# The layers' first layer norm, shift, weights and rotation tables placed beside the last causal attention units

**Trace summary.** One profiled execution on the slowest core, in us unless ns is written; L12 is line 12 of the kernel. 1 busy time (PEld: TensorE's weight loads), 2 busy tenths in 40 slices (PEclk: granted clock), 3 DMA queues, 4 the chain that ended last, 5 costly groups with the idle time before them and its releaser, 6 DMA issues. The chain is left out here.

```text
span 3290.0 us, 73875 instructions
## 1 busy us (share of the span) xinstructions
PE 2842.4 (86%) x29085; PEld 1576.1 (48%) x29181; DVE 2679.5 (81%) x4028; ACT 2142.6 (65%) x3276; POOL 1372.2 (42%) x811
## 2 busy tenths in 40 slices
PE   3999888888888889859988998899899889988998
PEld 1233233332333333326754665566466646755664
DVE  4999888888478789459977997899699879978995
ACT  2377677676745656637766775677477657766774
POOL 0200432425224200056644663666366636645661
PEclk8699999999978989879999999999999999999999
DMA  3200001010000010011111111111011101111110
GB/s 108 66 2 2 1 7 30 8 30 1 23 16 2 16 22 2 20 57 40 34 48 33 34 34 41 40 34 47 28 40 40 54 21 40 34 48 33 34 40 20
DMA packets 62986, 101.11 MB, mean 31 GB/s; under 512 B 20450, under 2 KB 45216, under 8 KB 61472
## 3 DMA queue, kind: packets, MB, share of 16 engines
q1 hardware_dynamic: 62636, 96.26, 10.5%
HBM read 38.30 MB, written 7.34 MB: 14 GB/s over the span
## 5 line engine op out<-in xcount | busy, mean ns | idle before, releaser
L841 DVE TENSOR_REDUCE a_part<-ps 128x1 f32<-128x512 f32 (+3 forms) x1664 | 989.0, 653 | 213.0 <-PE ps L546 204.7
L821 ACT ACTIVATE a_Pb<-ps 128x1024 f32<-128x1024 f32 (+3 forms) x832 | 762.3, 973 | 378.4 <-PE ps L707 376.5
L1225 PE MATMUL ps<-l_w_qkv,l_XS 128*128 128x512 f32 x1152 | 562.5, 623 | 118.4 <-DVE l_qn L1600 81.3
L546 PE MATMUL ps<-a_KS,a_QS 48*128 48x512 bf16 (+3 forms) x1664 | 475.4, 400 | 85.1 <-DMA a_QS<-pieces 37.0
L1163 POOL TENSOR_TENSOR l_sine<-l_qn,l_tab 128x512 f32<-128x512 f32 x192 | 343.6, 1790 | 248.9 <-DVE l_qn L1600 241.1
L1187 POOL TENSOR_TENSOR l_weights<-l_weights,l_rcp 128x1024 f32<-128x1024 f32 x96 | 182.6, 1903 | 487.9 <-DVE l_rcp L1637 487.9
L1225 PEld LDWEIGHTS ps<-l_w_qkv,l_XS 128*128 128x128 f32 x1152 | 206.2, 193 | 348.0 <-issue 151.8
L1587 DVE TENSOR_REDUCE l_bounded<-l_square 128x8 f32<-128x512 f32 x384 | 252.3, 678 | 106.9 <-ACT l_square L1436 89.7
L707 PE MATMUL ps<-a_QS,a_KS 50*128 50x512 bf16 (+3 forms) x1664 | 284.6, 385 | 61.4 <-ACT a_gate_up L755 15.7
L546 PEld LDWEIGHTS ps<-a_KS,a_QS 48*128 48x128 bf16 x1664 | 123.2, 96 | 429.5 <-DVE a_part L841 340.3
L1436 ACT ACTIVATE l_square<-ps 128x512 f32<-128x512 f32 x384 | 228.5, 598 | 134.6 <-PE ps L1225 133.9
(11 more groups left out here) (217 smaller groups left out, 4583.2 us busy)
## 6 DMA issues: line engine op xcount, KB each, us to landing
l_V_earlier<-l_V SPq DMA_DIRECT2D x96, 384.0 KB, 3.5
l_V_earlier<-l_V SPq DMA_DIRECT2D x96, 128.0 KB, 3.4
l_w_qkv<-in_L_ffn_Wqkv_dram SPq DMA_DIRECT2D x6, 1536.0 KB, 8.3
a_QS<-pieces SPq DMA_DIRECT2D x96, 64.0 KB
a_KS<-pieces SPq DMA_DIRECT2D x60, 64.0 KB
pieces<-a_piece SPq DMA_DIRECT2D x6, 512.0 KB, 2.6
pieces<-a_work SPq DMA_DIRECT2D x12, 256.0 KB, 2.7
l_w_o<-in_L_ffn_Wo_dram SPq DMA_DIRECT2D x6, 512.0 KB, 4.6
```

What stands on the lines that cost most here:

```text
L546: mm = e.matmul(bank[:, 0:width], QS[rows, c, pair, qt * P:(qt + 1) * P], KS[A][rows, pair, b * CH:b * CH + width], start=not masked, stop ...
L821: e.activation(Pb[:, n % 2, 2 * p:2 * p + 2, lo:CH], ps[:, 2 * p:2 * p + 2, lo:CH], ACT.Exp)\
L841: e.tensor_reduce(part[:, u % 2, column(h, qt), b:b + 1], bank[:, 0:width], AX.X, ALU.max)\
L1225: e.matmul(ps[:, (V_BANK[T] if i == 2 else 0) + b, :], XS[:, T * P:(T + 1) * P], w_qkv[:, at:at + CH], start=True, stop=True).then_inc(s.v ...
```

**Timings so far.**

| | us |
|---|---|
| time, median of 3 (lowest to highest) | 3284.66 (3282.99 to 3294.11) |
| the profiled execution: its own time | 3291.8 |
| its span in the trace | 3290.0 |
| PE busy in the span | 2842.4 (86%) |
| DVE busy | 2679.5 (81%) |
| ACT busy | 2142.6 (65%) |
| POOL busy | 1372.2 (42%) |
| from the last add to x of the attentions to the first projection of the layers | 1390.85 to 1424.03 in the trace |

**Computes.**

```python
x = x + _L0_attn_ref(_layernorm(x), L0_attn_w_qkv, L0_attn_w_proj)
x = x + _L0_ffn_ref(_layernorm(x), L0_ffn_w_gate, L0_ffn_w_up, L0_ffn_w_down)
x = x + _L1_attn_ref(_layernorm(x), L1_attn_Wq, L1_attn_Wk, L1_attn_Wv, L1_attn_Wo)   # causal, 16 heads of 8
x = x + _L1_ffn_ref(_layernorm(x), ...)

def _L1_ffn_ref(x, ...):                      # DEPTH = 6, 16 heads of 64, window 32
    for i in range(DEPTH):
        x = attn_layer(shift_tokens(x), Wqkv[i], q_scale[i], k_scale[i], Wo[i]) + x
        x = ffn_layer(shift_tokens(x), ln_g[i], ln_b[i], W1[i], b1[i], W2[i], b2[i]) + x
    return x

def shift_tokens(t):                          # the second half of the features comes from the token before
    a, s = jnp.split(t, 2, -1)
    s = jnp.pad(s, ((0, 0), (1, 0), (0, 0)))[:, :-1]
    return jnp.concatenate([a, s], -1)

def attn_layer(x, Wqkv, qs, ksc, Wo):
    q, k, v = split(x @ Wqkv)
    q, k = l2norm(q) * qs, l2norm(k) * ksc
    q = q * cos * scale + rotate_half(q) * sin * scale      # tables are cos, sin, times scale and qs
    k = k * cos / scale + rotate_half(k) * sin / scale
    return local_attention(q, k, v) @ Wo
```

**Modification.** For chunks 0 to 2 the layer norm in front of the layers is made at fixed steps of the causal units (its sums on DVE, its two wide passes on POOL, the square, root and the copies out of PSUM on ACT, the four transposes on PE); for chunk 3 the same follows the last add to x, at the end of the same block. ACT writes X and both halves of XS from PSUM. The first layer's projection weights, its scales and the base tables are loaded by the SyncE queue beside a causal unit, into memory that the attention has done with, and POOL makes the tables there. The block that cleared semaphores and the layer norm block are gone. Their memsets stand at the head of POOL's work in the layers' block, reduced to the parts that are read before they are written.

```diff
+    EARLY = {c: max(first_step[unit_of_chunk(NC + c + 1)] + 4, step_of(NC - 1, 66)) + 16 * (c == 1) for c in range(NC - 1)}
+    EARLY_SQUARE, EARLY_SUM, EARLY_ROOT, EARLY_TURN = 3, 4, 5, 8
+    SETTLED = step_of(NC - 1, 62)
...
+        turn_table.setdefault(EARLY[c] + EARLY_TURN, []).append(("z", c, 0))
...
-        KS = [sb("KS", [P, H // 2, N], BF16), sb("KS1", [P, H // 2, N], BF16)]
+        KS = [t.stack, sb("KS1", [P, H // 2, N], BF16)]
...
-        work = sb("work", [P, 4 * FN])
+        work = t.early
...
+                def load_layer(after):
+                    e.wait_ge(s.pv_done, first_step[NU // 2])
+                    e.dma_start(t.base, a["c_base"]).then_inc(s.base, 16)
+                    e.wait_ge(s.stored, 48 * NC)
+                    e.dma_start(t.w_qkv, a["L1_ffn_Wqkv"][0]).then_inc(s.base, 16)
+                    e.dma_start(t.const, a["c_const"]).then_inc(s.base, 16)
+                    for i, name in enumerate(("L1_ffn_q_scale", "L1_ffn_k_scale")):
+                        v = a[name][0].rearrange("(o d) -> o d", o=1)
+                        e.dma_start(t.scales[:, 2 * i, :], v.partition_broadcast(P)).then_inc(s.w_tab, 16)
+                        e.dma_start(t.scales[:, 2 * i + 1, 0:ROT], v[:, ROT:LD].partition_broadcast(P)).then_inc(s.w_tab, 16)
+                        e.dma_start(t.scales[:, 2 * i + 1, ROT:LD], v[:, 0:ROT].partition_broadcast(P)).then_inc(s.w_tab, 16)
 
                 stack_keys(0, slice(0, 2))
                 stack_queries(0, stack_q[0])
@@ -433,6 +452,9 @@
                         load_tables(tables_after[u])
                     if u in stack_after:
                         stack_chunk(stack_after[u])
+                        if stack_after[u] == NC - 1:
+                            load_layer(u)
...
+                def tables():
+                    e.wait_ge(s.base, 48)
+                    e.wait_ge(s.w_tab, 96)
+                    for i in range(4):
+                        e.tensor_tensor(t.tab[:, i, :, :], t.base[:, i, :, :],
+                                        t.scales[:, i, :].unsqueeze(1).to_broadcast([P, NT, LD]), ALU.mult).then_inc(s.table, 1)
...
+                e.wait_ge(s.stored, 48 * NC)
+                e.memset(t.XS[:, 0:1], 0.0).then_inc(s.prepared, 1)
+                for c in range(NC):
+                    centre(2 * NC + c)
+                    normalise(2 * NC + c)
+                    if c == 0:
+                        tables()
+                e.wait_ge(s.table, 4)
...
+                def turn_early(bank, c):
+                    e.wait_ge(s.ln_p, 2 * (2 * NC + c) + 2)
+                    for i in range(TC):
+                        tr = e.transpose(ps[:, bank, i * P:(i + 1) * P], xn[:, i, :], t.ident[:, :])
+                    tr.then_inc(s.st_ready, 1)
...
+                turn_early(0, NC - 1)
...
+                def take_early(bank, c):
+                    e.wait_ge(s.prepared, 1)
+                    lo, hi = c * CH, (c + 1) * CH
+                    end = min(hi, N - 1)
+                    e.copy(t.X[:, lo:hi], ps[:, bank, :]).then_inc(s.shifted, 1)
+                    e.copy(t.XS[0:P // 2, lo:hi], ps[0:P // 2, bank, :]).then_inc(s.shifted, 1)
+                    e.copy(t.XS[P // 2:P, lo + 1:end + 1], ps[P // 2:P, bank, 0:end - lo]).then_inc(s.exp_done, 1)
...
+                        if c < NC - 1 and n == EARLY[c] + EARLY_SQUARE:
+                            square(2 * NC + c)
+                        if c < NC - 1 and n == EARLY[c] + EARLY_ROOT:
+                            inverse_root(2 * NC + c)
...
+                square(3 * NC - 1)
+                inverse_root(3 * NC - 1)
+                e.wait_ge(s.st_ready, len(place) + 1)
+                take_early(0, NC - 1)
...
+                        if c < NC - 1 and n == EARLY[c]:
+                            mean(2 * NC + c)
+                        if c < NC - 1 and n == EARLY[c] + EARLY_SUM:
+                            variance(2 * NC + c)
...
+                mean(3 * NC - 1)
+                variance(3 * NC - 1)
...
-                for signal in t.spent:
-                    e.sem_clear(signal)
-
-        with ExitStack() as c0:
-            s0 = semaphores(c0, nc, "l0_", "load xT x clear ln_v ln_a")
-            ln_vector, ln_scalar = layer_norm(nc, t, t.x[:, :, :], tiles(xn[:, :]), tiles(ln_square), s0, NT)
-            with nc.Block() as block:
-                @block.sync
-                def _(e):
-                    for dst, name in ((base[:, :, :, :], "c_base"), (mask_c[:, :, :], "c_mask_c"), (const[:, :], "c_const")):
-                        e.dma_start(dst, a[name]).then_inc(s0.load, 16)
-                    e.wait_ge(s0.load, 48)
-
-                @block.gpsimd
-                def _(e):
-                    e.memset(XS[:, :], 0.0).then_inc(s0.clear, 1)
-                    e.memset(qT[:, :, :, :, :, :], 0.0)
-                    e.memset(kT[:, :, :, :], 0.0)
-                    e.memset(wT[:, :, :, :], 0.0)
-                    e.memset(V[:, :, :], 0.0)
-                    e.memset(means[:, :], 1.0 / P)
-                    e.memset(bounded[:, :, :], NORM_MIN ** 2)
-
-                @block.tensor
-                def _(e):
-                    e.wait_ge(s0.ln_v, 7)
-                    for i in range(NT):
-                        e.transpose(ps[:, i // TC, (i % TC) * P:(i % TC + 1) * P], tiles(xn[:, :])[:, i, :], t.ident[:, :])\
-                            .then_inc(s0.xT, 1)
-
-                @block.scalar
-                def _(e):
-                    ln_scalar(e)
-
-                @block.vector
-                def _(e):
-                    ln_vector(e)
-                    e.wait_ge(s0.xT, NT)
-                    e.tensor_copy(X[:, :], flat2(ps[:, 0:4, :])).then_inc(s0.x, 1)
-                    e.wait_ge(s0.x, 1)
-                    e.wait_ge(s0.clear, 1)
-                    shift_tokens(e, XS, X, s0.x)
...
-                load_weights(0)
+                e.sem_inc(s.w_qkv, 16)
+                e.dma_start(mask_c[:, :, :], a["c_mask_c"]).then_inc(s.seen, 16)
+                load_out(0)
...
-                e.sem_inc(s.tab, START)
+                e.sem_inc(s.tab, START + 4)
+                e.sem_inc(s.w_tab, 96)
                 e.sem_inc(s.rotated, START)
+                e.memset(kT[:, 0, :, 0:WIN], 0.0).then_inc(s.clear, 1)
+                e.memset(V[:, 2, :], 0.0).then_inc(s.clear, 1)
+                e.memset(wT[:, :, :, :], 0.0).then_inc(s.clear, 1)
+                e.memset(means[:, :], 1.0 / P).then_inc(s.clear, 1)
+                e.memset(bounded[:, :, :], NORM_MIN ** 2).then_inc(s.clear, 1)
+                e.memset(qT[:, :, :, :, :, :], 0.0).then_inc(s.clear, 1)
...
-                begin(0)
+                for i in range(2):
+                    rotate(0, 0, i)
...
+        t.early = sbo("early", [P, 4 * FN])
+        t.stack = sbo("stack", [P, H // 2, N], BF16)
+        tables = t.stack[:, :, :].rearrange("p h n -> p (h n)").bitcast(F32)
+        t.base = tables[:, 0:4 * NT * LD].rearrange("p (i t d) -> p i t d", i=4, d=LD)
+        t.tab = tables[:, 4 * NT * LD:8 * NT * LD].rearrange("p (i t d) -> p i t d", i=4, d=LD)
+        t.XS = t.early[:, 0:N]
+        t.w_qkv = t.early[:, N:N + 3 * INNER]
+        t.scales = t.early[:, N + 3 * INNER:N + 3 * INNER + 4 * LD].rearrange("p (i d) -> p i d", i=4)
+        t.const = t.early[:, N + 3 * INNER + 4 * LD:N + 3 * INNER + 4 * LD + 4]
```

More of the change, by code:

```diff
@@ L92, in attention_inputs @@
         ln_vector, ln_scalar = layer_norm(nc, t, t.x[:, :, :], xn[:, :, :], sq[:, :, :], s, NT)
-        t.spent += list(s)
         with nc.Block() as block:
@@ L293, in attentions @@
             turn_table.setdefault(step_of(c, r), []).append(turn)
+    for c in range(NC - 1):
+        turn_table.setdefault(EARLY[c] + EARLY_TURN, []).append(("z", c, 0))
     turns_at = lambda n: turn_table.get(n, [])
@@ L303, in attentions @@
                        "mrow_even mrow_odd st_ready exp_done pv_done os_done onorm rcp oT clear w_load a_load tab stored "
-                       "stack1_0 stack1_1 stack1_2 stack1_3 ones1 ln_v ln_p ln_a q_v q_p up_p f_add rot_p wrot")
+                       "stack1_0 stack1_1 stack1_2 stack1_3 ones1 ln_v ln_p ln_a q_v q_p up_p f_add rot_p wrot "
+                       "base w_tab table shifted prepared")
         stack_k = [s.stack_k0, s.stack_k1]
@@ L345, in attentions @@
         rows = lambda k: P if k < KT - 1 else KL
+        chunk_at = lambda m: m // 2 if m < 2 * NC else m - 2 * NC
         x_chunk = lambda c: t.x[:, TC * c:TC * (c + 1), :]
@@ L459, in centre @@
                     e.wait_ge(s.ln_v, 4 * m + 2)
-                    e.tensor_tensor(xc[:, :, :], x_chunk(m // 2), stat[:, 1, :].unsqueeze(2).to_broadcast([P, TC, P]),
+                    e.tensor_tensor(xc[:, :, :], x_chunk(chunk_at(m)), stat[:, 1, :].unsqueeze(2).to_broadcast([P, TC, P]),
                                     ALU.add).then_inc(s.ln_p, 1)
@@ L675, in beside @@
```

(70 more changed lines are left out.)

**Outcome.** About level: a run takes 0.47% less time than it did.

The changed kernel takes 3272.72 us, median of 5 runs (3261.48 to 3275.27), against 3284.66 us before (3280.55 to 3294.11, 5 runs): 0.9953 of the time, 95% interval 0.9934 to 0.9972. By the medians 11.9 us are saved, by the ratio 15.5; the forecast was 23.7. One later set of runs of the same kernel gave 0.9958 (0.9943 to 0.9973), another 0.9965 (0.9952 to 0.9979).

What follows compares the result with a forecast made beforehand. It took a serial chain of 32.5 us between attention and layers, where nothing overlaps, as the bound on the changed stretch. Savings of 23 + 4 + 2 - 6 = 23 us gave 3261 us, range 3249 to 3273.

Steps and rivals of the forecast that it cites:

- The serial chain: Last add to x to the layers' first projection: 32.5 us shrink to 9.4 with only chunk 3 left, saving 23 us.
- The wait for the tables: Before the layers' first cosine: the 5.2 us wait goes, less perhaps 1 us for memsets, counted as 4 us saved.
- The clock: First four projections, 3.78 us: after a shorter pause PE may be granted its clock sooner, counted as 2 us saved.
- The early chunks: Chunks 0 to 2 beside causal units: DVE, ACT and PE work plus a bubble per borrowed score bank, 6 us cost.
- The loads: Loads of tables and weights beside a causal unit: they run alongside it and should cost nothing.
- the way in which it might fail: Causal units: steps stall and loads hold up row maxima; 12 us a chunk, 36 us back, about 3292 us; slower 0.02.

**Why the prediction was right in its direction and too large in its size.**

The kernel became faster, as forecast, and 3272.72 us lies in the range, 0.3 us inside its edge of 3273; but 23.7 us were forecast and 12 came (15.5 by the ratio of the runs). That it lies inside is luck: in two later sets of runs the same kernel took 3276.9 and 3278.35 us, where the kernel before took 3290.78 and 3288.76.

**The main cause.** The handover from attention to layers became 27.8 us shorter (74.95 to 47.11 us from the last copy of an attention output to the first row maxima of the layers). Part of this was given back in the causal units (the later 16 of the attention's 32 units, each one chunk of 512 queries and four heads), and more than the 6 us that were forecast; the first pair of traces, in which the changed kernel's is its shortest run, shows only 0.8 us of it. Timed twice more on one chip, the kernel was 14 and 10 us under the kernel before. The largest part that the forecast lacked is the place of the large loads: with the loads of tables and weights issued one unit later (and the tables made one chunk later to suit) the kernel was 8 to 9 us faster (median 3269.13 against 3278.35 us on the same chip; the intervals of the two ratios leave 0.4 to 16 us). In the two traces the 27th unit, whose PE waits for small loads still in flight, took 45.12 us with the large loads in the old place and 38.97 with the later ones; the kernel before took 38.22, without early work in that unit. Smaller parts are the clock (1.7 us) and the layer norm beside the units (about 2 us more than forecast), both below.

**The serial chain: right.** The forecast was 32.5 us down to 9.4 between the add to x and the first projection. From the end of the add to the projection it is now 9.47 us; start to start it went from 33.18 to 10.16 us, 23.0 saved.

**The wait for the tables: right.** 5.2 us were to go, less 1 for memsets. From the first projection to the first cosine it went from 12.57 to 7.04 us; the memsets cost nothing that can be seen.

**The clock: wrong.** 2 us were counted because PE would be at full clock sooner. The first four projections took 3.43 us instead of 3.78: the granted clock over them was 0.57, so for most of them PE was still at 1.2 GHz, as in the kernel before (0.50). In the last 10 us before them its only work was the transposes of one chunk, 1.12 us. Nor did the layers behind give anything back in the first pair of traces: 1832.87 us against 1829.72.

**The early chunks: right in kind, some 2 us too low.** 6 us were counted for making the layer norm of chunks 0 to 2 beside the causal units. The unit that holds the transposes of two of them took 47.98 us with them and 43.00 without, both at a granted clock of 0.96; the unit that holds the third's took 44.60 with and 41.08 without, at waits for DMA of 6.23 and 6.10 us and clocks of 0.81 and 0.84. That is about 8.4 us for the three, the difference of the waits taken off, and each chunk's transposes make PE wait 1.76 us for the last of ACT's three copies out of the borrowed score bank. With one copy instead of three the wait was 0.68 us and a unit with the transposes of one chunk 1.2 us shorter, 34.21 against 35.42. Leaving the three chunks out made the whole kernel 9.5 us faster by the medians, 8.2 by the ratios, uncertain by about 8; so the size rests on the traces more than on the times.

**The loads: the step that failed.** "The loads run beside a unit and should cost nothing." They are issued right behind the 24 small loads that bring chunk 3's keys and queries, which the next scores need. In the kernel before PE waited 3.35 us for these. With the large loads behind them it waited 4.3, 5.3, 6.1, 6.2 and 6.75 us in five traces on one chip; with the large loads a unit later, 1.85 us on the same chip as the last. Three more traces with the large loads in this place had hardly any wait (0, 0.55 and 0.69 us), of which more below. The wait costs about its own length and a little more: of the 6.15 us between the two units above (45.12 and 38.97) 4.90 are the longer wait. Through 14.5 us behind the wait of 6.75 us PE was granted a clock of 0.50, that is 1.2 GHz, where it had been at 2.4 GHz before it; but behind the wait of 1.85 us the clock was 0.57 through 13 us too, so most of this half clock is not the price of the large loads. Against the kernel before the wait itself grew by 1 to 3.4 us; the 8 to 9 us by the times are more than these traces account for, and the times are rough. The prediction named loads that hold up a transfer only as the way in which it might fail, and thought of the row maxima rather than of this stack.

The Trainium skill, "DMA: Bandwidth & Descriptors", "Queues, rings and completion order", says that the descriptors of one ring are consumed in ring order but that "data descriptors carry no barrier, so a later one may finish its write before an earlier one". That a later load finished ahead of an earlier one isn't shown here: the 2048 KB load landed 19.9 us after its issue at 1163.16, behind the small ones. What the trace does show is that both moved at once: the rate rises from 76 to 145 GB/s while the small loads are still out, so being issued first didn't keep the engines for them. The Trainium skill, "TensorE: Matmul & The Clock Gate", "Part 1: The HAM clock gate", says that the clock falls to 1.2 GHz once PE has been idle and returns to 2.4 GHz after sustained work. The fall agrees: it came within the wait of 6.75 us, over which the mean was 0.80. The return didn't follow here: PE was busy for 12.26 of the 14.47 us behind the wait and stayed at 0.50, and the measurement decides.

**The rivals.** That the missing part is scatter was refuted: the same kernel timed again saved 14 and 10 us. That a shorter pause of PE is repaid with more time at half clock later isn't shown: 12.6 us of pause put back cost 12.2 us, uncertain by about 6.

**What stays open.** Why the small loads land in time in some executions: the changed kernel's shortest run has no wait, and on another chip two variants with the large loads in the old place waited only 0.55 and 0.69 us. There the small loads ran at 85 and 86 GB/s over nine microseconds before the large ones began, and at 102 in that shortest run, against 71 in the kernel before and 76 in the changed kernel on the first chip, where the wait was 3.35 and 6.75 us. The changed kernel wasn't timed on that chip, so what it saves there is not known. Nor is it settled whether the place of the loads matters by more than this wait: on that chip the later loads were 27.3 us under the kernel before by the ratio, and the kernel with one copy and the loads in the old place 25.0, closer together than their intervals can tell.

**What to carry to other kernels.**

Work that is moved under a busy stage has to be priced on the queues as well as on the engines: before a large load is put "beside" something, look in the trace at which small transfers are still in flight there and who waits for them. When a change moves work off a serial path, compare the two traces stage by stage: a pair of single executions here differed by 30 us where the medians differed by 12, and 6.4 us of that lay in a stage that the change doesn't touch.

**What the runs showed of the hardware.**

- The base table's load of 2048 KB took 19.9 us from issue to landing when issued behind the small loads, and 8.3 us when issued a unit later; PE's wait for the small loads was 6.75 us in the one and 1.85 in the other. Both sides lose.
- Ten copies of 128x2048 from SBUF to SBUF on DVE took 12.6 us, 1.26 each, while the copy of the same shape out of PSUM in the kernel before took 2.29 us.
- After a wait of PE of 6.75 us the granted clock was 0.50 through the next 14.47 us, although PE was busy for 12.26 us of them. A long wait for DMA isn't needed for that: in the changed kernel's shortest run, without it, the clock was 0.50 from 1177.0 to 1190.5 us, with PE busy for 12.50 of the 13.5.
